# Two output biases of a graph network: added to rows by GpSimd instead of by products on TensorE

## The diff under test

`upd_b2` joins the rows that are broadcast to all partitions. GpSimd adds it to the normalised rows `n_xn` and `a_xdn` in place, once TensorE has transposed them, and adds `b2b` to `n_x1` in place, once ScalarE has normalised it and its store has landed. VectorE waits for these additions before it adds the rows to PSUM. The bias products, the splitting of the biases into bf16 parts and their loads go. On VectorE the affine of the edge group moves ahead of the output addition of the step.

```diff
-                    biased_rows_product(psV, UPD_B2, [a_uT], upd_W2s, 0).then_inc(A["o_ps"], 1)
+                    rows_product(psV, [a_uT], upd_W2s, 0, TILES).then_inc(A["o_ps"], 1)
...
-                        biased_rows_product(psD, B2B, [n_v0T[p % 2], n_v1T[p % 2]], W2bs, TILES * half_).then_inc(N["o_ps"], 1)
+                        rows_product(psD, [n_v0T[p % 2], n_v1T[p % 2]], W2bs, TILES * half_, TILES).then_inc(N["o_ps"], 1)
...
-                    if p == 0:
-                        pe.wait_ge(bias_rows_in, 48)
-                    for half_ in range(2):
-                        last = biased_rows_product(psD, UPD_B2, [n_uT[p % 2]], upd_W2s, TILES * half_)
-                    last.then_inc(N["d_ps"], 1)
+                    rows_product(psD, [n_uT[p % 2]], upd_W2s, 0, PAIR_TILES).then_inc(N["d_ps"], 1)
```

On VectorE, `bias_split` is gone, and in the loop:

```diff
                     affine(p, T, PAIR_TILES, n_t[p % 2], n_x1[p % 4], N["z"], 2 * (p + 1), N["zb"])
+                e = k - 2
+                if even and edge(e):
...
+                    affine(2 * e + 3, ET, TILES, a_t, a_new[e % 2], A["z"], e + 1, A["zb"])
                 p = s - 4
                 if pair(p):
                     if pair(p - 2):
                         dve.wait_ge(n_out_stored[p % 2], landed(p - 2, 2))
+                    dve.wait_ge(N["x1b"], p + 1)
...
                 p = s
                 if pair(p):
                     dve.wait_ge(N["d_ps"], p + 1)
+                    dve.wait_ge(N["hb"], p + 1)
...
                     dve.wait_ge(A["o_ps"], e + 1)
+                    dve.wait_ge(A["hb"], e + 1)
```

On GpSimd, behind the accumulating load and the edge addition of the step, and ahead of its gathers and scatters:

```diff
+            def add_row(t, row, n):
+
+                return pool.tensor_tensor(tiles(t), tiles(t), row.unsqueeze(1).broadcast_to([P, n, P]), ALU.add)
...
+                p = s + 1
+                if pair(p):
+                    if p == 0:
+                        pool.wait_ge(free_in, 16)
+                    pool.wait_ge(N["hT_ps"], p + 1)
+                    add_row(n_xn[p % 2], upd_b2_b, PAIR_TILES).then_inc(N["hb"], 1)
+                p = s - 3
+                if pair(p):
+                    pool.wait_ge(N["x1n"], p + 1)
+                    pool.wait_ge(n_x1_stored[p % 4], landed(p, 4))
+                    add_row(n_x1[p % 4], b2b_b, PAIR_TILES).then_inc(N["x1b"], 1)
+                e = k
+                if not even and edge(e):
+                    pool.wait_ge(A["sd_ps"], e + 1)
+                    add_row(a_xdn[e % 2], upd_b2_b, TILES).then_inc(A["hb"], 1)
```

More of the change, by code:

```diff
@@ L62, in build @@
         one = sb("one", [1, 1])
-        free_b = sb("free_b", [P, 3, P])
-        gamma_b, beta_b, b2b_b = (free_b[:, k, :] for k in range(3))
+        free_b = sb("free_b", [P, 4, P])
+        gamma_b, beta_b, b2b_b, upd_b2_b = (free_b[:, k, :] for k in range(4))
         msg_W1s = sb("msg_W1s", [P, 3, P])
@@ L75, in build @@
         b2a_full = sb("b2a_full", [P, 2])
[L77 to L81, removed]
         msg_W2T = sb("msg_W2T", [P, P])
@@ L166, in build @@
         W = sems("folded", "pe dve rows_in")
-        bias_in, bias_chain, bias_rows_in = map(sem, ("bias_in", "bias_chain", "bias_rows_in"))
         S = sems("batch", "stats link var sd norms")
-        N = sems("n", "xn hT_ps hT u_ps uT d_ps t z zb x1n h1T_ps h1T v0_ps v1_ps v0T v1T o_ps out")
+        N = sems("n", "xn hb x1b hT_ps hT u_ps uT d_ps t z zb x1n h1T_ps h1T v0_ps v1_ps v0T v1T o_ps out")
         n_x_in, n_x1_in, n_x1_stored = (slot_sems(f"n_{w}", 4) for w in ("x_in", "x1_in", "x1_stored"))
         n_out_stored = slot_sems("n_out_stored", 2)
-        A = sems("a", "xsn xdn sd_ps sdT m_ps mT sum u_ps uT o_ps t z zb new")
+        A = sems("a", "hb xsn xdn sd_ps sdT m_ps mT sum u_ps uT o_ps t z zb new")
         a_xs_in, a_attr_in, a_stored = (slot_sems(f"a_{w}", 2) for w in ("xs_in", "attr_in", "stored"))
@@ L230, in _ @@
             load_x(0)
-            sp.dma_start(bias_rest[:, 0, :, :], free_rows[2:4, :].rearrange("(o k) f -> o k f", o=1)).then_inc(bias_in, 16)
             sp.dma_start(nextc[:, :, :], next_cols).then_inc(next_in, 16)
@@ L253, in _ @@
                     sp.wait_ge(L["counts_out"], 32)
[L254 to L257, removed]
                 if s == 2:
@@ L347, in rows_product @@
                 return last
[L349 to L359, removed]
             def fold_first():
@@ L550, in _ @@
             weights(W2bs, W2b, last_w_in)
-            act.dma_start(free_b[:, :, :], free_rows[0:3, :].rearrange("(o k) f -> o k f", o=1).broadcast_to([P, 3, P])
+            act.dma_start(free_b[:, :, :], free_rows.rearrange("(o k) f -> o k f", o=1).broadcast_to([P, 4, P])
                           ).then_inc(free_in, 16)
@@ L765, in lists_third @@
                 dve.reciprocal(rcount, count3).then_inc(L["rcount"], 1)
[L767 to L779, removed]
             for r in range(2):
@@ L783, in _ @@
             dve.memset(one[:, :], 1.0)
-            dve.memset(ones3[:, :], 1.0)
             dve.memset(eps[:, :], LN_EPS).then_inc(const_ready, 1)
@@ L800, in _ @@
                     affine(p, T, PAIR_TILES, n_t[p % 2], n_x1[p % 4], N["z"], 2 * (p + 1), N["zb"])
+                e = k - 2
+                if even and edge(e):
+                    dve.wait_ge(S["norms"], 2 * e + 3 + 3)
+                    if edge(e - 2):
+                        dve.wait_ge(a_stored[e % 2], landed(e - 2, 2))
+                    affine(2 * e + 3, ET, TILES, a_t, a_new[e % 2], A["z"], e + 1, A["zb"])
                 p = s - 4
@@ L815, in _ @@
                     last = stats(an, s, XD, TILES, a_xd[e % 4])
[L816 to L821, removed]
                 p = s - 2
@@ L842, in _ @@
                     dve.wait_ge(A["o_ps"], e + 1)
+                    dve.wait_ge(A["hb"], e + 1)
                     dve.tensor_tensor(a_t[:, :], a_xdn[e % 2][:, :], psV_lo, ALU.add).then_inc(A["t"], 1)
                 if s == -2:
-                    bias_split()
                     lists_first()
```

## The program it belongs to

```python
h = relu(layernorm(x))
# layer 0
m   = relu(concat(h[src], h[dst], edge_attr) @ msg_W1 + msg_b1) @ msg_W2 + msg_b2
agg = segment_sum(m, dst)
upd = relu(concat(h, agg) @ upd_W1 + upd_b1) @ upd_W2 + upd_b2
x   = x + (layernorm(h + upd) * gamma + beta)
# layer 1
h   = relu(layernorm(x))
m   = relu(concat(h[src], edge_attr) @ W1a + b1a) @ W1b + b1b
agg = segment_sum(m, dst) / max(count, 1)
x   = x + relu(concat(h, agg, u) @ W2a + b2a) @ W2b + b2b
```

## Baseline

| | whole execution | stretch 900 to 1300 us (first phase) |
|---|---|---|
| span | 2438.1 us | 400 us |
| PE busy | 2337.7 us (96%) | 396.94 us |
| DVE busy | 1951.4 us (80%) | 349.47 us |
| ACT busy | 1616.5 us (66%) | 314.78 us |
| POOL busy | 1389.1 us (57%) | 205.19 us |
| granted TensorE clock | 0.989 of full | 1.00 of full |
| DMA | 144 GB/s | 0.56 of the engines' time, 153 GB/s |

### Profiler output for the unedited kernel

One profiled execution on the slowest core, in us unless ns is written; L12 is line 12 of the kernel. 1 busy time (PEld: TensorE's weight loads), 2 busy tenths in 40 slices (PEclk: granted clock), 3 DMA queues, 4 the chain that ended last, 5 costly groups with the idle time before them and its releaser, 6 DMA issues.

```text
span 2438.1 us, 38139 instructions
## 1 busy us (share of the span) xinstructions
PE 2337.7 (96%) x11383; PEld 1468.8 (60%) x11383; DVE 1951.4 (80%) x7317; ACT 1616.5 (66%) x3092; POOL 1389.1 (57%) x1380
## 2 busy tenths in 40 slices
PE   3899999999999999999999999999996999999997
PEld 2566666666666666666666666666663555555554
DVE  6888888889889889889888888888865577667663
ACT  3778778877877877877877787777862333434332
POOL 5555555554554554544544545545425787888886
PEclk8999999999999999999999999999998999999999
DMA  5555655665665664655555555555334444444442
GB/s 151 133 150 151 157 154 146 161 157 141 163 164 130 166 167 124 172 161 128 167 160 135 160 161 143 156 157 150 112 116 125 143 129 137 136 132 139 128 135 64
DMA packets 185563, 351.10 MB, mean 144 GB/s; under 512 B 37834, under 2 KB 90968, under 8 KB 185359
## 3 DMA queue, kind: packets, MB, share of 16 engines
q1 hardware_dynamic: 131150, 245.61, 31.6%
q0 software_dynamic: 51744, 101.48, 20.1%
q10 hardware_dynamic: 2464, 1.58, 0.2%
HBM read 220.85 MB, written 129.25 MB: 144 GB/s over the span
## 4 chain that ended last, share of the span: by engine, by line
PE 85%; POOL 7%; issue 3%; DVE 2%; ACT 1%; DMA 1%; POOLq 0%; SPq 0%; ACTq 0%; DVEq 0%
PE psD L357 25%; PE psV L332 16%; PE psU L332 16%; PE psT L327 8%; PE psD L350 5%; PE psD L332 4%; POOL out L935 3%; POOL room L931 3%; PE psU L327 2%; PE psV L357 2%; PE psV L453 2%; PE psU L345 2%; PE psV L454 2%; POOL room L1006 1%; PE psV L452 1%
## 5 line engine op out<-in xcount | busy, mean ns | idle before, releaser
L537 ACT ACTIVATE room<-room,an_shift,an_rstd 128x128 f32<-128x128 f32 x1568 | 622.7, 483 | 11.3 <-DVE an_shift L696 11.3
L677 DVE BATCH_NORM_STATS2 an_stats<-room 128x6 f32<-128x128 f32 x2352 | 481.6, 277 | 8.9 <-DMA room<-x 5.6
L941 POOL DMA_DIRECT2D room<-x x98 | 94.7, 966 | 550.3 <-DVE room L712 550.3
L357 PE MATMUL psD<-W2bs,room 128*128 128x128 f32 x3136 | 402.1, 281 | 0.0
L357 PEld LDWEIGHTS psD<-W2bs,room 128*128 128x128 f32 x3136 | 364.8, 191 | 44.4 <-issue 44.4
L327 PEld LDWEIGHTS psT<-ident,room 128*128 128x128 f32 x1960 | 226.9, 142 | 182.1 <-issue 140.6
L327 PE MATMUL psT<-ident,room 128*128 128x128 f32 x1960 | 259.7, 276 | 47.2 <-ACT room L537 27.4
L527 ACT ACTIVATE room<-psT 128x1024 f32<-128x1024 f32 (+1 forms) x294 | 251.1, 872 | 11.7 <-PE psT L327 11.7
L935 POOL DMA_INDIRECT out<-room,rowidx x196 | 205.8, 1050 | 58.0 <-issue 52.3
L931 POOL DMA_INDIRECT room<-x_scratch,src_row x196 | 197.5, 1008 | 70.5 <-issue 67.8
L357 PE MATMUL psD<-upd_W2s,room 128*128 128x128 f32 x1568 | 228.8, 289 | 0.0
(11 more groups left out here) (118 smaller groups left out, 3837.2 us busy)
## 6 DMA issues: line engine op xcount, KB each, us to landing
room<-x SPq DMA_DIRECT2D x98, 512.0 KB
room<-x POOLq DMA_DIRECT2D x98, 512.0 KB, 5.6
x_scratch<-room SPq DMA_DIRECT2D x98, 512.0 KB, 4.8
out<-room SPq DMA_DIRECT2D x98, 512.0 KB
a_room<-edge_attr_T SPq DMA_DIRECT2D x49, 256.0 KB, 3.2
a_same<-same_scratch SPq DMA_DIRECT2D x49, 256.0 KB, 3.4
x_scratch<-a_room SPq DMA_DIRECT2D x49, 256.0 KB, 7.8
room<-x_scratch SPq DMA_DIRECT2D x49, 256.0 KB, 3.9
```

The costliest lines, as they stand in the source:

```text
L357: last = pe.matmul(tile(ps, j), tile(part, j), weights[:, h, :], start=False, stop=(h == len(parts) - 1 and j == first + TILES - 1))
L537: last = act.activation(tile(dst, j), tile(src, j), func, bias=an.shift[r][:, c:c + 1], scale=an.rstd[r][:, c:c + 1])
L677: last = dve.bn_stats(norms.stats[b % 2][:, first + j, :], tile(src, j))
L941: pool.dma_start(dst, src, accum_op=ALU.add).then_inc(semaphore, 16)
```

## A guess before measuring

TensorE sets the first phase's time before; GpSimd becomes the bound at 36.1 us per two steps against 36.3. 2441 - 10 (gain) + 25 (collisions) - 3 (start) gives about 2453 us, 8 times in 10 between 2400 and 2530 us.

## Measured

Change in run time: +9.8%.

The changed kernel took 2681.53 us, the median of 4 runs (2673.98 to 2683.48), beside 2439.93 us before: a ratio of 1.098, 95% interval 1.096 to 1.101. It is 241.6 us slower.

What follows compares the result with a forecast made beforehand.

Steps and rivals of the forecast that it cites:

- The bias products, 140 us at most: First phase, TensorE: removing them saves 2.8 us of 36.3 us in two steps, up to 140 us over 49 pairs.
- GpSimd as the new bound, 36.1 us in two steps: First phase: GpSimd's 24.2 us plus 11.3 us of additions and 0.6 us of gaps, leaving only 10 us gain in all.
- The collisions, 0.5 us in two steps and 25 us in all: Two large GpSimd additions reach into VectorE's next affine; operations exclude each other, costing 0.5 us per pair, 25 us in all.
- The row it rested on: Profile row of a VectorE addition with two SBUF inputs: 0.69 us as a rule, 1.57 us at worst, near GpSimd's additions.

## Looking back

### Why the prediction was wrong

The kernel went from 2439.9 us to 2681.5 us. The prediction was 2453 us, with 2400 to 2530 us as its range, added up from three terms: 140 us at most for the bias products, nearly all of it given back by GpSimd as a new bound, and 25 us for collisions of GpSimd's additions with VectorE. So it had the direction, but what it put at 25 us turned out to be the main part of the outcome.

**The main cause, shown.** GpSimd's additions read SBUF, and VectorE's operations with two SBUF inputs can't run meanwhile. With the same waits and the same order, but zeros written where GpSimd added, the kernel took 2369.1 us, 312 us less, while GpSimd was busy for the same 334 us of 400 (in a shorter step: the fills take less time than the additions); with next to no work in their place it took 2365.2 us. Beside zeros alone the small operations took 0.23 us at most; what waits were left (0.70 us on the mean for the difference) lay beside the one addition per edge group that the kernel before had too. In the changed kernel the difference of the batch statistics, an operation of 0.24 us that VectorE needs in every step, took 2.76 us on the mean and up to 6.4 us, because two additions of 2.5 us and one of 1.3 us stand back to back just where it comes. That alone is 258 us more (282 against 24), on an engine that was 87% busy in the first phase before and now holds 52% of the chain that ended last (before, TensorE held 85%). The granted clock of TensorE also fell, to 0.94 in the first phase from 1.00; it was at 1.00 in the kernel with zeros. What the clock costs apart from the waits wasn't separated.

**The bias products, 140 us at most: right as an upper bound.** They were 7.8% of the chain through two steps, 2.8 us of 36.3 us. Without them and without the additions the kernel took 2365 us, 74 us less than before. That is half of the 140 us. The rest didn't come out: VectorE and TensorE still wait for each other once in a step. The moved affine (below), which costs 20 us by itself, has a part in that.

**GpSimd as the new bound, 36.1 us in two steps: not what set the time.** The 1024-column addition takes 2.53 us, as estimated at 2.5. In one pair of steps read from the trace, 41.3 us long, GpSimd waited 1.9 us for TensorE's transposes, so its own work came to 39.4 us, not 36.1: indirect DMAs that meet VectorE's affine take longer (1.30 us on the mean for 0.98). Still it isn't what the chain goes through: of the whole chain GpSimd holds 8%, and its costliest lines there, 4% each, are gathers and scatters of the second phase. With as much GpSimd time per step as the fills take, the pair of steps went down to 35.0 us. Whether GpSimd would bound the kernel if nothing collided wasn't measured: the fills were shorter than the additions.

**The collisions, 0.5 us in two steps and 25 us in all: the step that failed.** The prediction let the two large additions reach into VectorE's next affine and put 0.5 us in two steps for operations that exclude each other. That they do was right; what was met, and the size, were wrong, the size by a factor of more than ten. Measured, the statistics difference alone waits 2 x (3.07 - 0.24) = 5.7 us in two steps, while an affine operation takes 0.348 us on the mean, against 0.345 before. The prediction counted what one addition may cost one VectorE operation. It left out that an operation of 0.24 us waits as long as a large one; that three additions in a row, 6.3 us, hold it as one; and that the difference, the sum and the shift of the statistics have two SBUF inputs as well. The row it rested on, an addition of VectorE with a median of 0.69 us and 1.57 us at most, came from the second phase of the kernel before, where most of these operations took their 0.69 us, so the two seldom met. The trace of the kernel before also has the small difference of that phase, which has two SBUF inputs as well: 0.17 us at the median and 1.44 us at most (ns, min/median/max):

```profile
L683 DVE TENSOR_TENSOR bn_diff<-bn_stats x49: 171/172/1437, 1856.6 to 2392.0; 128x8 f32<-128x8 f32 x49
```

The Trainium skill (SBUF — State Buffer, "Who interferes with whom") says that a VectorE instruction with two SBUF inputs contends with a GpSimd instruction that reads SBUF and not with one that only writes. The traces agree: 6.33 us behind three reading additions, 0.23 us at most beside fills.

**What was not weighed: the moved affine.** The change also puts the affine of the edge group, 2.3 us in every second step, ahead of the output addition for which TensorE waits. Moved alone in the kernel before, it made 2438.6 us into 2458.4 us. Put back in the changed kernel, it brought 2681.5 us only to 2665.4 us. It is a small second cause, of 16 to 20 us.

**Where the additions fall decides about the collision, and cutting them up doesn't help.** With the last bias alone on GpSimd, VectorE's statistics difference took 0.23 us: an addition begun straight behind the affine meets only operations that read one SBUF tile. In the changed kernel both large additions stand behind the wait for TensorE's transposes and begin some 8 us behind the end of the affine, and by its trace it is there that they meet the statistics. The additions of `upd_b2` alone were not run. With every addition cut into tiles of 128 columns the kernel took 2772.5 us, and one VectorE operation waited 8.17 us through 16 pieces.

**Open.** The kernel with only the last bias on GpSimd took 2494.5 us, where 2376 us was expected. Its pairs of steps alternate between 36.7 us at a granted clock of 1.00 and 38.3 us at 0.96, where 35.0 us was forecast. The moved affine explains some 20 us of the 118, the pairs with the lower clock some 41 us, and most of the rest is that TensorE waits 1.5 us for VectorE's output addition, so that the products left out gave nothing back. Why the clock falls in every second pair stays open.

### What to carry to other kernels

Before work goes to GpSimd, list the operations of VectorE with two SBUF inputs, the small ones first: each may wait for a whole GpSimd operation that reads SBUF, and for those behind it, so that here 11 us of additions in two steps cost VectorE 6 us, although both engines had time to spare before. Put such additions where VectorE reads PSUM or one tile, and look up where in the step the wait ahead of them ends. An experiment that keeps the waits and the occupation but takes the reads away prices the collision in one run.

### What the runs showed of the hardware

- A VectorE operation with two SBUF inputs that comes behind GpSimd additions stays blocked through several of them in a row: 6.33 us through three, 8.17 us through an edge addition and 16 pieces. In other places the two take turns: eight affine operations beside pieces took 3.72 us in place of 2.2. Fills of GpSimd block nothing of the kind: 444 small operations beside them took 0.23 us at most.
- VectorE's affine can slow GpSimd's indirect DMAs: 3.71 us for one that meets it, against 0.98 us. Of 246 that overlap an affine in the changed kernel (100 to 1700 us), 111 took over 1.2 us; of the other 368 none took over 1.11 us. In the kernel with fills this happened too (3.60 us), and that kernel was still 70 us faster than the one before.
- After a wait of 1.5 us TensorE's granted clock was at 0.50 (1.2 GHz) for some 2 us in one kernel (and at 0.66 in the 2 us behind), and at 1.00 after a wait of 1.52 us in another.
